# Row maxima over two PSUM banks at a time, value sums in one bank, and rotated queries and keys stored from GpSimd

**Trace summary.** How to read it: one execution, slowest core, us unless ns; L and a number is a source line. 1 busy time by engine, 2 the same in 40 slices (tenths; PEclk the granted TensorE clock), 3 DMA queues, 4 the chain that set the end, 5 groups by cost and what they waited for, 6 DMA issues and landing times. The chain is left out here.

```text
span 6033.2 us, 152703 instructions
## 1 busy us (share of the span) xinstructions
PE 5399.2 (89%) x63724; PEld 2979.9 (49%) x63724; DVE 3882.6 (64%) x7180; ACT 2751.7 (46%) x5442; POOL 872.4 (14%) x667
## 2 busy tenths in 40 slices
PE   6599999999996886999999999978997998957889
PEld 3245545555553553355555545535655555624445
DVE  5698989989892225889898989932243662234422
ACT  1057777777773212477777777741221111111211
POOL 2497920000000113000000000000132000021100
PEclk9789999999997998799999999988999999978889
DMA  5412210110102215100101010012101011056610
GB/s 180 141 54 81 69 47 22 30 30 23 33 6 79 70 51 163 32 26 27 31 22 33 19 33 24 15 54 83 48 18 51 25 37 49 24 101 121 119 58 28
DMA packets 302544, 325.59 MB, mean 54 GB/s; under 512 B 91729, under 2 KB 264017, under 8 KB 293201
## 3 DMA queue, kind: packets, MB, share of 16 engines
q1 hardware_dynamic: 264528, 276.31, 16.3%
q0 software_dynamic: 4064, 25.18, 1.2%
q10 hardware_dynamic: 33312, 14.95, 1.2%
HBM read 204.43 MB, written 111.42 MB: 52 GB/s over the span
## 5 line engine op out<-in xcount | busy, mean ns | idle before, releaser
L395 DVE TENSOR_REDUCE a_piece_max<-a_first_ps 128x1 f32<-128x512 f32 (+3 forms) x4608 | 2673.9, 638 | 335.7 <-PE a_first_ps L279 194.7
L355 ACT ACTIVATE a_exps<-a_second_ps 128x512 f32<-128x512 f32 (+3 forms) x4608 | 2262.0, 566 | 987.2 <-PE a_second_ps L259 587.4
L259 PE MATMUL a_first_ps<-a_k_rows,a_q_rows 96*32 96x512 bf16 (+3 forms) x18432 | 1868.6, 372 | 122.0 <-DMA a_v_cols<-v_cols 97.9
L259 PE MATMUL a_second_ps<-a_q_rows,a_k_rows 98*32 98x512 bf16 (+3 forms) x18432 | 1843.1, 363 | 10.8 <-ACT a_exps L355 10.7
L303 PE MATMUL a_acc_ps<-a_exps,a_v_cols 128*32 128x512 f32 (+3 forms) x9216 | 1202.0, 557 | 0.5 <-ACT a_exps L355 0.5
L259 PEld LDWEIGHTS a_second_ps<-a_q_rows,a_k_rows 98*32 98x32 bf16 x18432 | 684.5, 96 | 673.0 <-ACT a_exps L355 283.5
L259 PEld LDWEIGHTS a_first_ps<-a_k_rows,a_q_rows 96*32 96x32 bf16 x18432 | 643.9, 96 | 669.2 <-DVE a_piece_max L395 314.3
L1074 PE MATMUL f_up_ps<-f_xt,f_wi 128*128 128x512 f32 x896 | 411.0, 602 | 6.9 <-DMA f_bias_out<-in_L_ffn_down_bias_dram 6.9
L928 POOL MEMSET m_spread<- 16x256 f32 x2 | 0.6, 301 | 2712.1 <-POOLq L2275 2712.1
L1085 PE MATMUL f_y_ps<-f_wd,f_act_t 128*128 128x256 f32 x1792 | 392.1, 379 | 0.0
L303 PEld LDWEIGHTS a_acc_ps<-a_exps,a_v_cols 128*32 128x32 f32 x9216 | 329.5, 110 | 100.4 <-issue 1.0
(11 more groups left out here) (227 smaller groups left out, 4754.0 us busy)
## 6 DMA issues: line engine op xcount, KB each, us to landing
v_cols<-p_v_tiles SPq DMA_DIRECT2D x16, 1024.0 KB, 7.0
a_v_cols<-v_cols SPq DMA_DIRECT2D x32, 512.0 KB
f_raw<-x SPq DMA_DIRECT2D x32, 512.0 KB, 4.5
q_parts<-p_parts SPq DMA_DIRECT2D x32, 384.0 KB, 2.7
k_parts<-p_parts SPq DMA_DIRECT2D x32, 384.0 KB, 2.6
a_q_rows<-q_parts SPq DMA_DIRECT2D x32, 384.0 KB
a_k_rows<-k_parts SPq DMA_DIRECT2D x32, 384.0 KB
x<-f_y SPq DMA_DIRECT2D x24, 512.0 KB, 3.2
```

Of the source, the lines that this page charges most:

```text
L259: done = pe.matmul(out[c:c + 32], left[:, c:c + 32], right, start=start, stop=stop, tile_position=(0, c))
L355: nc.scalar.activation(exps[:, t % NE, start:BANK], second_ps[:, t % NS, start:BANK], ACT.Exp, scale=HD ** -0.5).then_inc(exp_ready, 1)
L395: nc.vector.reduce_max(piece_max[:, qt, piece:piece + 1], first_ps[:, slot, 0:width], AX.X).then_inc(first_read, 1)
```

**Old kernel.**

| | us |
|---|---|
| median of 3 runs | 6028.73 (6027.31 to 6029.26) |
| the profiled execution: its own time | 6035.04 |
| the profiled execution: span of the trace | 6033.2 |
| busy over the span: PE, DVE, ACT, POOL | 5399.2, 3882.6, 2751.7, 872.4 |
| busy in 600 to 1600 us (first causal attention): PE, DVE, ACT | 981.61, 901.46, 743.29 |
| busy in 3000 to 4000 us (second causal attention): PE, DVE, ACT | 977.13, 860.83, 748.56 |
| busy in 5400 to 5770 us (attention over heads): PE, DVE, ACT, POOL | 272.04, 147.38, 69.92, 54.35 |

**Computes.**

```python
# L0_attn_a and L0_attn_b (called twice in all), H = 16, d_k = 16, S = 4096
scores = jnp.einsum('bhqd,bhkd->bhqk', Q, K) / jnp.sqrt(d_k)
scores = jnp.where(causal, scores, -jnp.inf)
out = jnp.einsum('bhqk,bhkd->bhqd', jax.nn.softmax(scores, axis=-1), V)
# L1_attn_b: attention between the 16 heads of each token
q, k = apply_rope(q), apply_rope(k)
att = jax.nn.softmax(jnp.einsum('bthd,btgd->bthg', q, k) / jnp.sqrt(Dh), axis=-1)
out = jnp.einsum('bthg,btgd->bthd', att, v)
```

**Patch.** The first pass is cut into units of up to 1024 keys (two banks). TensorE fills both banks, and VectorE then takes the maximum of both in one instruction. Two such units are held in place of three banks, and a transpose of maxima takes one of the two. A block's transpose comes two units after the block's end, where it came five tiles after. The fourth bank for this comes from the value sums: the sums of the first four query blocks and of the last four share one bank, so each quarter of its partitions is copied out by ScalarE when its first block is done, and TensorE waits for that copy ahead of the next round's value matmuls. In the attention over heads GpSimd issues the store of the rotated tile itself, behind the addition that makes it, and SyncE no longer waits for it in its own order.

```diff
-LAG = 5
+LAG = 2
+UNIT = 2 * BANK
...
-            for piece, k0 in enumerate(range(0, keys, BANK)):
-                width = min(BANK, keys - k0)
+            for piece, k0 in enumerate(range(0, keys, UNIT)):
+                units.append((qt, k0, min(UNIT, keys - k0), piece))
...
-    FS, NS, NE = 3, 3, 8
+    FS, NS, NE = 2, 3, 8
...
-        first_ps = ps("first_ps", [P, FS, BANK])
+        first_ps = ps("first_ps", [P, FS, UNIT])
-        acc_ps = ps("acc_ps", [P, 2, BANK])
+        acc_ps = ps("acc_ps", [P, BANK])
...
             def first_job(h, j):
-                pe.wait_ge(first_read, h.at(J, j + 1))
+                if at == 0:
+                    pe.wait_ge(first_read, h.at(U, u + 1))
...
-                done.then_inc(first_ready, 1)
+                if last:
+                    done.then_inc(first_ready, 1)
...
             def times_v(h, g):
+                if g == 0:
+                    pe.wait_ge(acc_read, h.at(READS, 1))
+                elif g - 1 in FIRST_END:
+                    pe.wait_ge(acc_read, h.at(READS, 2 + FIRST_END.index(g - 1)))
...
             def copy_out(h, g):
+                if g in FIRST_END:
+                    p = FIRST_END.index(g)
+                    act.wait_ge(pv_done, h.at(T, NE + 4 * g + p + 1))
+                    nc.scalar.copy(out_t[32 * p:32 * p + VW, 0, :], acc_ps[32 * p:32 * p + VW, :]).then_inc(acc_read, 1)
...
                     nc.vector.reduce_max(piece_max[:, qt, piece:piece + 1], first_ps[:, slot, 0:width],
...
 # attention over heads, SyncE
-                if it + 2 < CHUNKS:
-                    for r in range(4):
-                        store_rotated(it + 2, r)
                 if 0 <= it + 1 < CHUNKS:
                     load_queries_keys(it + 1)
...
 # attention over heads, GpSimd
                 pool.tensor_tensor(rotated[:, b], rot_a[:, b], rot_b[:, b], ALU.add).then_inc(rotation_made, 1)
+                pool.wait_ge(rotation_made, done + 1)
+                m = r % 2
+                pool.dma_start((k_dram, q_dram)[r // 2][m * P:(m + 1) * P, n * CHUNK:(n + 1) * CHUNK],
+                               rotated[:, b, :]).then_inc(rotation_stored[n % 2][b], DMA)
```

More of the change, by code:

```diff
@@ L101, with first_pass_units @@
 PART_FROM = [0, 4, 8, 12, 16]
-LAG = 5
-def first_pass_jobs():
-    jobs, due = [], []
+LAG = 2
+UNIT = 2 * BANK
+def first_pass_units():
+    units, due = [], []
     for n, part in enumerate(MAX_PARTS):
@@ L110, in first_pass_jobs @@
             keys = (qt + 1) * P
-            for piece, k0 in enumerate(range(0, keys, BANK)):
-                width = min(BANK, keys - k0)
-                last = k0 + width == keys
-                jobs.append((qt, k0, width, qt * P - k0 if last else None, piece))
+            for piece, k0 in enumerate(range(0, keys, UNIT)):
+                units.append((qt, k0, min(UNIT, keys - k0), piece))
                 due = [(wait - 1, of) for wait, of in due]
                 if due and due[0][0] == 0:
-                    jobs.append(("turn", due.pop(0)[1]))
+                    units.append(("turn", due.pop(0)[1]))
         due.append((LAG, n))
-    return jobs + [("turn", n) for _, n in due]
+    return units + [("turn", n) for _, n in due]
+def first_pass_jobs(units):
+    jobs = []
+    for u, unit in enumerate(units):
+        if unit[0] == "turn":
+            jobs.append((u, 0, 0, True, None))
+            continue
+        qt, k0, width, _ = unit
+        for at in range(0, width, BANK):
+            part = min(BANK, width - at)
+            last = at + part == width
+            jobs.append((u, at, part, last, qt * P - k0 if last and k0 + width == (qt + 1) * P else None))
+    return jobs
 def second_pass_rounds():
@@ L138, in attention @@
     ident_bf, ident_f, mask_first, mask_second = consts
-    jobs = first_pass_jobs()
+    units = first_pass_units()
+    jobs = first_pass_jobs(units)
     rounds = second_pass_rounds()
-    J = len(jobs)
-    turns = [j for j, job in enumerate(jobs) if job[0] == "turn"]
-    ends = [max(j for j, job in enumerate(jobs) if job[0] in part) for part in MAX_PARTS]
+    J, U = len(jobs), len(units)
+    turns = [u for u, unit in enumerate(units) if unit[0] == "turn"]
+    ends = [max(u for u, unit in enumerate(units) if unit[0] in part) for part in MAX_PARTS]
     R, T = len(rounds), 4 * len(rounds)
     LEAD = 23.5
-    columns = [0 if job[0] == "turn" else job[2] for job in jobs]
+    columns = [job[2] for job in jobs]
     begun = [sum(columns[:j]) / sum(columns) * R - LEAD for j in range(J)]
     ahead = sum(t < 0 for t in begun)
-    ready = sum(j < ahead for j in turns)
-    FS, NS, NE = 3, 3, 8
-    COPIES = (max(i for i, tiles in enumerate(rounds) if any(t[1] < 4 for t in tiles)), R - 1)
+    ready = sum(u < jobs[ahead][0] for u in turns)
+    FS, NS, NE = 2, 3, 8
+    FIRST_END = [4 * p + 3 for p in range(4)]
+    READS = 5
     LOADED = 7 * DMA
@@ L169, in attention @@
         out_t = sb("out_t", [P, 2, BANK], F32)
-        piece_max = sb("piece_max", [P, TILES, S // BANK], F32)
+        piece_max = sb("piece_max", [P, TILES, S // UNIT], F32)
         neg_max = sb("neg_max", [P, TILES], F32)
@@ L206, in store_shift @@
                 part = MAX_PARTS[n]
-                sp.wait_ge(first_read, h.at(J, FS + turns[n] + 1))
+                sp.wait_ge(first_read, h.at(U, FS + turns[n] + 1))
                 for row, half in ((ROWS, shift_hi), (ROWS + 1, shift_lo)):
@@ L213, in store_out @@
             def store_out(h, s):
-                sp.wait_ge(acc_read, h.at(2, s + 3))
+                sp.wait_ge(acc_read, h.at(READS, 1 + (READS if s else READS - 1)))
                 for c in range(4):
@@ L230, in step @@
                 store_out(h, 1)
-            sp.sem_inc(acc_read, 2)
+            sp.sem_inc(acc_read, 1)
             sp.sem_inc(first_read, FS)
@@ L262, in first_job @@
             def first_job(h, j):
-                slot = (h.r * J + j) % FS
-                pe.wait_ge(first_read, h.at(J, j + 1))
-                if jobs[j][0] == "turn":
-                    n = jobs[j][1]
+                u, at, width, last, diagonal = jobs[j]
+                slot = (h.r * U + u) % FS
+                if at == 0:
+                    pe.wait_ge(first_read, h.at(U, u + 1))
+                if units[u][0] == "turn":
+                    n = units[u][1]
                     part = MAX_PARTS[n]
@@ L272, in first_job @@
                     return
-                qt, k0, width, diagonal, _ = jobs[j]
-                done = by_quarters(first_ps[:, slot, 0:width], q_rows[0:ROWS, h.slot, qt * P:(qt + 1) * P],
-                                   k_rows[0:ROWS, h.slot, k0:k0 + width], start=True, stop=diagonal is None)
+                qt, k0 = units[u][0:2]
+                done = by_quarters(first_ps[:, slot, at:at + width], q_rows[0:ROWS, h.slot, qt * P:(qt + 1) * P],
+                                   k_rows[0:ROWS, h.slot, k0 + at:k0 + at + width], start=True, stop=diagonal is None)
                 if diagonal is not None:
@@ L297, in times_v @@
             def times_v(h, g):
+                if g == 0:
+                    pe.wait_ge(acc_read, h.at(READS, 1))
+                elif g - 1 in FIRST_END:
+                    pe.wait_ge(acc_read, h.at(READS, 2 + FIRST_END.index(g - 1)))
                 for p, (kt, c, start, _) in enumerate(rounds[g]):
-                    if kt == 0 and c in (0, S // BANK - 1):
-                        pe.wait_ge(acc_read, h.at(2, 1 + c // 4))
                     pe.wait_ge(exp_ready, h.at(T, NS + 4 * g + p + 1))
-                    pe.matmul(acc_ps[32 * p:32 * p + VW, c // 4, start:BANK], v_cols[:, h.slot, kt, :],
+                    pe.matmul(acc_ps[32 * p:32 * p + VW, start:BANK], v_cols[:, h.slot, kt, :],
                               exps[:, (4 * g + p) % NE, start:BANK], start=kt == 0, stop=kt == 4 * c + 3,
@@ L350, in _, with exponentials @@
         def _(act):
-            def exponentials(h, g):
+            def exponentials(h, g, copies=nothing):
                 for t, (_, _, start, _) in enumerate(rounds[g], 4 * g):
@@ L356, in exponentials @@
                                          ACT.Exp, scale=HD ** -0.5).then_inc(exp_ready, 1)
+                    if t % 4 == 2:
+                        copies()
             def step(h, last):
@@ L360, in step @@
                     if g + 1 < R:
-                        exponentials(h, g + 1)
+                        exponentials(h, g + 1, lambda: copy_out(h, g))
                     elif not last:
-                        exponentials(h.next(1), 0)
-                    if g in COPIES:
+                        exponentials(h.next(1), 0, lambda: copy_out(h, g))
+                    else:
                         copy_out(h, g)
             def copy_out(h, g):
[L368 to L371, removed]
+                if g in FIRST_END:
+                    p = FIRST_END.index(g)
+                    act.wait_ge(out_stored[0], h.past(4 * DMA, 0))
```

(37 more changed lines are left out.)

**Outcome.** Slower: a run takes 5.8% more time than it did.

The changed kernel takes 6379.62 us (median of 4 runs, 6379.30 to 6386.12) against 6028.99 us before: slower, at a ratio of 1.0584 (95% interval 1.0566 to 1.0602), or 351 us. The profiled execution has a span of 6378.0 us.

The account below looks back on a forecast made before the run. The prediction took TensorE, with VectorE close behind, to bound the causal attentions, and a chain through SyncE's queue the attention over heads. Sum: 6029 - 100 + 40 - 65 = 5904 us, range 5815 to 6005.

Parts of the forecast that it names:

- Maxima: Causal attentions: of some 330 us of TensorE waits behind maxima, 100 us taken as removed; with two slots the rest stays.
- VectorE's work: Reads of maxima: 80 a head in place of 144; 64 saved in 32 heads at 146 ns, up to 300 us.
- Value sums: Causal attentions: five ScalarE copies a head instead of two, TensorE waiting for all; 57 us more, about 40 showing.
- Stores from GpSimd: Attention over heads: rotation stores on GpSimd let loads go some ten microseconds earlier in each of eight chunks; 65 us gained.
- The other side: Causal attentions: two coarse slots stop TensorE 0.05 us longer at 2560 units, 128 us, giving 6149 us; slower at 0.10.

**Why the prediction was wrong.**

**Maxima: the step that failed.** The prediction said that with VectorE less busy, TensorE's waits for maxima would shrink, and took 100 us as removed; of two slots for three it said only that the rest of the waits stays. TensorE's standing time behind the maxima grew instead, and the two causal attentions lost 421 us.

The main cause is how long a unit holds its slot, with only two slots. TensorE's program puts value matmuls and second-pass tiles between the two banks of a unit, the read of 1.22 us begins only when the second is full, and neither bank is free before its end: 2.46 us on average over the 1664 units of 1024 columns, and 3.25 in one case, where the second bank was full 1.95 us after the first matmul. Two slots at 2.46 us take in 512 columns every 0.62 us at best; three banks at 1.44 us each, as before, took them in every 0.48 us (both are estimates from the traces' means). When no slot is free TensorE, whose order is fixed, stops, and with it ScalarE, whose wait for second-pass scores rose from 191.5 to 233.7 us in 1000. Filling the two banks of a unit without a break brought the hold down to 2.04 us and gave back 216 us; reading each bank as soon as it was full brought it to 2.07 and gave back 220; four single banks in the same PSUM space, in the kernel before, lost nothing (6023 us). No run gave the units a third slot.

A second part is the transposes of maxima: each, of 0.27 us, takes one of the two slots, and the next unit waits for a whole read. Leaving them out gave back 119 us, or 75 on top of the unbroken fill. How much of that the change added isn't shown, since the kernel before has the same 160 transposes and no run left them out there. In the kernel before TensorE stood 36.5 us in the whole run for the block's maxima ahead of them, after the change 49.3, so their earlier place, two units behind the block's end, shows in that wait with some 13 us.

The account of the 421 us is then 216 for the fill, up to 75 more for the transposes, and 39 for the copies of the value sums if they cost here what they cost alone, which no run shows. Some 90 us or more are left; that short units at the diagonal also take a whole slot may explain them, but no run took this apart.

Nor do the runs show 100 us to be gained. The prediction read them from the idle time of weight loads, which it put at 330 us in both stages (its own rate gives 353, the whole trace 401); the matmuls themselves stood only 18.4 us behind the maxima in the whole run. With the value sums in one bank, a fourth single bank cut the weight loads' wait from 76.0 to 18.1 us in 1000, and that was worth 45 us (6068 to 6023).

**VectorE's work.** The prediction took 300 us off VectorE from the difference of two records (682 ns for 512 columns, 1218 estimated for 1024). The record came out as 1221 ns, but the busy time of the maxima fell only from 2673.9 to 2562.6 us, by 111. The records of successive reads overlap: 4608 at a mean of 638 ns would be 2940 us, and only 2673.9 were busy, so some 266 us of their length overlapped before, against 83 after (2560 at 1033.6 ns make 2646). A difference of record lengths is not a saving of engine time. The fixed part that the records show is about 145 ns (682 ns less 512 columns at the 1.05 ns a column between the sizes). For a bf16 operation of 2048 elements the Trainium skill, "VectorE: DVE Perf Modes", section "Side-by-side: where the cycles go for N=2048 bf16", states some 150 cycles to start an instruction and 8 to fill the pipe, at 0.96 GHz, an estimate of 165 ns. The trace's 145 ns for a float32 read of PSUM comes near it.

**Value sums.** The prediction gave 40 us for five copies a head instead of two, as waits of TensorE for them. With the sums in one bank and nothing else changed the kernel took 39 us more, so the size is right. The way is not shown: in that run TensorE's recorded waits for the copies are 1.4 us in the whole execution, and in the changed kernel too. The match is in part luck, and what the 39 us are made of stays open. The Trainium skill, "PSUM — Partial Sum Buffer", section "PSUM bank collisions raise a hardware error", states that engines may use different quadrants of 32 partitions of one bank at the same time. No run here shows it: none of the 128 copies of one quadrant in the changed kernel's trace runs while a value matmul does.

**Stores from GpSimd.** The prediction expected that the loads no longer stand behind the rotated tiles in SyncE's queue, and gave 65 us; the stage lost 67 between its first score and its last addition (374.1 to 306.8 us). In the four other runs that keep these stores it took 307 to 313 us, in the two with the stores still in SyncE's queue 374 and 379. VectorE's wait for raw rows fell from 60.7 to 17.6 us. Right in size and in mechanism, with one reservation: the mean granted clock between the first score and the last addition also rose from 0.86 to 0.95, and TensorE's busy time there fell from 290.1 to 278.7 us, so some 11 of the 67 us may be the clock's.

**The other side.** As the strongest way to a slower kernel the prediction named the mechanism, two coarse slots that stop TensorE longer than three fine ones, at 0.05 us for each of 2560 units, and gave slower a chance of 0.10. Less 39 us for the copies, 382 us were lost in the causal attentions, or 0.15 us a unit: three times as much. What was missing was to follow one unit through TensorE's order, from its first matmul to its release, and to set that against the time in which two slots come round.

**What to carry to other kernels.**

A buffer's cost is the time from the first write into it to its release, not the time of its read: before merging two buffers into one, add up what the writer's fixed order puts between the two writes, the read, and the release, and see that it fits into the time in which the slots come round. When a merge is wanted, move the writes together first (here worth 216 us), and keep small odd users (here the transposes) out of the slots if they have another place to go. An engine that is busy for 86 to 90% is a reason to look at who waits for it, not yet a reason that less work on it shortens the end.

**What the runs showed of the hardware.**

One VectorE instruction read across two PSUM banks in 1221 ns, against 682 for one bank: the step is 539 ns for 512 columns, and crossing the bank cost nothing that the records show. Successive single-bank reads overlapped enough for 634 ns of busy time each in 600 to 1600 us (794.0 us for 1252) where each record has 682.
